# Attention's output projection as three fp32r passes over split operands, with the gated product in place and buffers regrouped

## What was changed

The attention's output weight `wo` is split once into `wo_h` and `wo_l`, and the gated product of each batch into `ZH` and `ZL`; the projection becomes `mm3`. The gated product overwrites `ONA`, the second rotated key overwrites `KS`. To make room, the bias rows move into `be_rows` (rows 2 and 3 there, picked by a second ones matrix), `ZH` and `ZL` take the buffers of the scan layer's input weight, the raw `wo` is loaded late into a routing buffer, and the rows fetched ahead for batches 3 to 7 go to other buffers, with batch 3's fetch released earlier (by `arg_done`).

```diff
-        KS, KC, KSN, V = part(3, T, D), part(4, T, D), part(5, T, D), part(6, T, D)
+        KS, KC, V = part(3, T, D), part(4, T, D), part(6, T, D)
-        ON, ONA, UT, ZT = part(8, T, D), part(9, KD, L), part(10, KD, L), part(11, KD, L)
+        ON, ONA, UT = part(8, T, D), part(9, KD, L), part(10, KD, L)
+        ZH, ZL = win_h, win_l
...
-        thirds = [w[:].rearrange("p k n -> p (k n)").rearrange("p (t d) -> p t d", t=T).bitcast(F32) for w in (win_h, win_l)] + [wout_s[:]]
+        thirds = [wout_s[:], part(5, T, D), part(11, T, D)]
+        wo_raw = XNR[0][:, 0:KD, 0:D]
...
-            sp.dma_start(wo_s[:], wo.rearrange("(k p) n -> p k n", p=P)).then_inc(ld_wo, 16)
...
-            sp.wait_ge(rows_zeroed, 2)
+            sp.wait_ge(rows_zeroed, 1)
...
-            sp.dma_start(rows[0:2, :].bitcast(F32), bias_both[:, NE * D:]).then_inc(rows_in, 16)
-            sp.dma_start(be_rows[0:2, :].bitcast(F32), bias_both[:, 0:NE * D]).then_inc(be_in, 16)
+            sp.dma_start(be_rows[2:4, 0:ROWS_W].bitcast(F32), bias_both[:, NE * D:]).then_inc(rows_in, 16)
+            sp.dma_start(be_rows[0:2, :].bitcast(F32), bias_both[:, 0:NE * D]).then_inc(rows_in, 16)
...
+                if n == 1:
+                    sp.wait_ge(added, 2)
+                    sp.dma_start(wo_raw, wo.rearrange("(k p) n -> p k n", p=P)).then_inc(ld_wo, 16)
...
             def out_products(b):
-                pe.wait_ge(b_z, b * KD + KD)
+                pe.wait_ge(b_zl, b * KD + KD)
                 for h in range(2):
                     for t in (2 * h, 2 * h + 1):
                         acc = GB[4 + h][:, (t % 2) * D:(t % 2 + 1) * D]
-                        for c in range(KD):
-                            pe.matmul(acc, ZT[:, c, t * P:(t + 1) * P], wo_s[:, c, :], start=(c == 0), stop=False)
-                        last = pe.matmul(acc, ones2[:, :], row("bo"), start=False, stop=True)
+                        mm3(pe, acc, [(ZH[:, c, t * P:(t + 1) * P], ZL[:, c, t * P:(t + 1) * P], wo_h[:, c, :], wo_l[:, c, :])
+                                      for c in range(KD)], more=True)
+                        last = pe.matmul(acc, ones_r[:, :], row("bo"), start=False, stop=True)
                     last.then_inc(b_out, 1)
...
+            def z_high(b):
+                for c in range(KD):
+                    act.wait_ge(b_z, b * KD + c + 1)
+                    if c == 0 and after_first(b):
+                        act.wait_ge(b_out, b * 2)
+                    act.activation(ZH[:, c, :], ONA[:, c, :], ACT.Copy).then_inc(b_zh, 1)
...
                 if has1:
                     u_part(b + 1)
-                    if routes:
-                        route_copies(b - 1, 1)
+                z_high(b)
+                if routes and has1:
+                    route_copies(b - 1, 1)
                 if has2:
                     high_part(b + 2, LN_B, b_u, (b + 2) * KD)
...
-            pool.memset(rows[:, :].bitcast(F32), 0.0).then_inc(rows_zeroed, 1)
             pool.memset(be_rows[:, :].bitcast(F32), 0.0).then_inc(rows_zeroed, 1)
...
                 if has4:
-                    if b:
-                        pool.wait_ge(added, b + 2 + 1)
+                    pool.wait_ge(added, b + 2 + 1)
                     fetch(b + 4, 0)
...
-            pool.wait_ge(e_mm, 2 * ROUNDS * PAIRS)
+            pool.wait_ge(arg_done, 1)
             fetch(3, 0)
             fetch(3, 1)
...
-                    dve.tensor_tensor(ZT[:, c, :], UT[:, c, :], ONA[:, c, :], ALU.mult).then_inc(b_z, 1)
+                    dve.tensor_tensor(ONA[:, c, :], UT[:, c, :], ONA[:, c, :], ALU.mult).then_inc(b_z, 1)
+
+            def z_low(b):
+                for c in range(KD):
+                    dve.wait_ge(b_zh, b * KD + c + 1)
+                    dve.tensor_tensor(ZL[:, c, :], ONA[:, c, :], ZH[:, c, :].bitcast(F32), ALU.subtract).then_inc(b_zl, 1)
...
                 if has3:
                     add_choice(b + 3, 1)
                     moments(b + 3, LN_B, added, b + 4)
+                z_low(b)
                 if has2:
                     low_part(b + 2, LN_B)
```

More of the change, by code:

```diff
@@ L75 @@
 CON, CON_W = columns(("ident", P), ("mask", P), ("pos", L), ("before", P), ("expert", NE), ("first", NE),
-                     ("place", B * T), ("tile", TILES))
+                     ("place", B * T), ("tile", TILES), ("row_pairs", 2))
 PAR, PAR_W = columns(("bin", MI), ("dp", MI), ("bp", MI * DS), ("cp", MI * DS), ("bq", KD), ("bu", KD), ("theta", KD),
@@ L93, in shape_constants @@
     c[:, slice(*CON["tile"])] = np.arange(TILES)[None, :]
+    for i in range(2):
+        c[2 * i:2 * i + 2, CON["row_pairs"][0] + i] = 1
     return c
@@ L114, in build @@
         we_h, we_l = sb("we_h", [P, KD, NE * D], F32R), sb("we_l", [P, KD, NE * D], F32R)
-        be_rows, rows = sb("be_rows", [P, NE * D], F32R), sb("rows", [P, ROWS_W], F32R)
+        be_rows = sb("be_rows", [P, NE * D], F32R)
         unused = sb("unused", [2, 1])
-        ones_f, ones2 = sb("ones_f", [P, P]), sb("ones2", [P, P], F32R)
-        wout_s, wo_s = sb("wout_s", [P, MI, D]), sb("wo_s", [P, KD, D])
+        ones_f = sb("ones_f", [2, 1])
+        ones2, ones_r = sb("ones2", [P, P], F32R), sb("ones_r", [P, P], F32R)
+        wout_s = sb("wout_s", [P, MI, D])
+        wo_h, wo_l = sb("wo_h", [P, KD, D], F32R), sb("wo_l", [P, KD, D], F32R)
         bc_s, g_s = sb("bc_s", [P, MI * DS]), sb("g_s", [P, MI])
@@ L219, in build @@
             sem(n) for n in ("win_hi", "win_lo", "wq_hi", "wq_lo", "we_hi", "we_lo"))
-        bias_hi, bias_lo, bias_out, rows_in, be_in, ones_done, bc_done, g_done = (
-            sem(n) for n in ("bias_hi", "bias_lo", "bias_out", "rows_in", "be_in", "ones_done", "bc_done", "g_done"))
+        bias_hi, bias_lo, bias_out, rows_in, ones_done, bc_done, g_done = (
+            sem(n) for n in ("bias_hi", "bias_lo", "bias_out", "rows_in", "ones_done", "bc_done", "g_done"))
         before_done = sem("before_done")
@@ L256, in build @@
         stored = sem("stored")
+        wo_hi, wo_lo, b_zh, b_zl = (sem(n) for n in ("wo_hi", "wo_lo", "b_zh", "b_zl"))
         LN_A, LN_B = 0, 1
@@ L285, in row @@
         def row(name):
-            return rows[:, slice(*ROWS[name])]
+            return be_rows[:, slice(*ROWS[name])]
         def two_tiles(b, h):
@@ L426, in wout_products @@
                         pe.matmul(acc, y[:, m, t * P:(t + 1) * P], wout_s[:, m, :], start=(m == 0), stop=False)
-                    last = pe.matmul(acc, ones2[:, :], row("bout"), start=False, stop=True)
+                    last = pe.matmul(acc, ones_r[:, :], row("bout"), start=False, stop=True)
                 last.then_inc(a_out, 1)
@@ L488, in _ @@
             pe.wait_ge(ld_wout, 16)
-            pe.wait_ge(rows_in, 16)
-            pe.wait_ge(ones_done, 1)
+            pe.wait_ge(rows_in, 32)
+            pe.wait_ge(ones_done, 2)
             pe.wait_ge(before_done, 1)
@@ L589, in _ @@
             pe.wait_ge(we_lo, B)
-            pe.wait_ge(be_in, 16)
             experts(0)
@@ L603, in kv_products @@
                                          wq_h[:, k, D:3 * D], wq_l[:, k, D:3 * D]) for k in range(KD)], more=True)
-                    pe.matmul(GB[t % 2], ones2[:, :], row("bkv"), start=False, stop=True).then_inc(b_kv, 1)
+                    pe.matmul(GB[t % 2], ones_r[:, :], row("bkv"), start=False, stop=True).then_inc(b_kv, 1)
             def feature_products(b, first_col, done):
@@ L629, in outer_products @@
                 for c in range(KD):
-                    for s, kk in enumerate((KC, KSN)):
+                    for s, kk in enumerate((KC, KS)):
                         g = 2 * c + s
@@ L701, in _ @@
             pe.wait_ge(trig_n, 4)
-            pe.wait_ge(ld_wo, 16)
             transposes(0, LN_B)
@@ L708, in _ @@
             transposes(1, LN_B)
+            pe.wait_ge(wo_lo, 1)
             b_body(0, 0, True, True, False, False)
@@ L800, in _ @@
             high_part(1, LN_A, a_win, MI)
-            act.wait_ge(fills_p, 2)
-            act.activation(ones2[:, :], ones_f[:, :], ACT.Copy).then_inc(ones_done, 1)
             act.wait_ge(ld_con, 16)
+            for i, ones in enumerate((ones2, ones_r)):
+                act.activation(ones[:, :], con[:, CON["row_pairs"][0] + i:CON["row_pairs"][0] + i + 1].to_broadcast([P, P]),
+                               ACT.Copy).then_inc(ones_done, 1)
             act.activation(before[:, :], con[:, slice(*CON["before"])], ACT.Copy).then_inc(before_done, 1)
@@ L912, in _ @@
             experts(1)
+            act.wait_ge(ld_wo, 16)
+            act.activation(wo_h[:], wo_raw, ACT.Copy).then_inc(wo_hi, 1)
             def kv_parts(b, tiles):
@@ L942, in affine @@
                     if after_first(b):
-                        act.wait_ge(b_z, b * KD)
+                        act.wait_ge(b_zl, b * KD)
                     act.activation(ONA[:, c, :], TB[c], ACT.Identity, scale=lnw_s[:, c:c + 1],
@@ L1592, in k_parts @@
                     dve.wait_ge(b_outer, b)
```

(13 more changed lines are left out.)

## The computation

```python
qkvu = x @ Wqkvu.T + bqkvu
q, k, v, u = jnp.split(qkvu, 4, axis=-1)
...
out = (out - mu) * jax.lax.rsqrt(var + EPS) * ln_w + ln_b
out = u * out
return out @ Wout.T + bout
```

## Where the time went without the edit

| what | value |
|---|---|
| median of 3 runs | 706.5 us (703.84 to 712.97) |
| profiled execution | 704.15 us, span 702.3 us |
| mean granted clock of TensorE | 0.916 |
| TensorE busy | 582.7 us, 83% of the span |
| VectorE busy | 496.8 us, 71% |
| ScalarE busy | 245.3 us, 35% |
| GpSimd busy | 373.5 us, 53% |
| chain that ended last, by engine | PE 39%, DVE 17%, issue 12%, POOL 10%, DMA 9% |

### Its profile

How to read it: one execution, slowest core, us unless ns; L and a number is a source line. 1 busy time by engine, 2 the same in 40 slices (tenths; PEclk the granted TensorE clock), 3 DMA queues, 4 the chain that set the end, 5 groups by cost and what they waited for, 6 DMA issues and landing times.

```text
span 702.3 us, 13851 instructions
## 1 busy us (share of the span) xinstructions
PE 582.7 (83%) x3728; PEld 520.1 (74%) x3729; DVE 496.8 (71%) x1659; ACT 245.3 (35%) x496; POOL 373.5 (53%) x375
## 2 busy tenths in 40 slices
PE   2799888898898699789999999999986798596840
PEld 2578777786798698678888888898875698595840
DVE  4799899878758757646897787967657648355535
ACT  2543234431243444531341332414121255253420
POOL 3222777658524175242767877542506677777660
PEclk9999999998899999989999999999998899879865
DMA  9430211132587788420112212100301576668769
GB/s 316 137 126 16 76 62 62 53 122 85 156 270 243 232 280 267 157 60 8 54 38 69 76 62 68 54 32 31 108 15 62 161 204 197 196 182 288 234 186 346
DMA packets 61048, 94.69 MB, mean 135 GB/s; under 512 B 9263, under 2 KB 44980, under 8 KB 60983
## 3 DMA queue, kind: packets, MB, share of 16 engines
q1 hardware_dynamic: 41688, 41.68, 19.9%
q0 software_dynamic: 13600, 35.97, 14.9%
q10 hardware_dynamic: 5696, 16.27, 6.4%
HBM read 47.35 MB, written 48.62 MB: 137 GB/s over the span
## 4 chain that ended last, share of the span: by engine, by line
PE 39%; DVE 17%; issue 12%; POOL 10%; DMA 9%; SPq 4%; ACT 4%; ACTq 0%; POOLq 0%; DVEq 0%
POOL slots L1014 5%; PE ps L665 5%; DMA work<-slots 4%; PE ps L447 3%; PE ps L280 3%; PE ps L512 3%; PE ps L525 3%; DMA work<-chosen 3%; PE ps L281 3%; PE ps L282 3%; PE ps L426 3%; PE ps L526 3%; PE ps L527 3%; DVE work L1196 2%; SPq L353 2%
## 5 line engine op out<-in xcount | busy, mean ns | idle before, releaser
L1014 POOL DMA_INDIRECT slots<-XNR,IDX x128 | 141.3, 1104 | 113.0 <-DVE IDX L1291 79.5
L1063 POOL DMA_INDIRECT chosen<-work,DEST x80 | 81.7, 1022 | 30.0 <-issue 17.1
L512 PE MATMUL ps<-con,work 128*128 128x128 f32 x320 | 54.2, 298 | 30.6 <-DMA work<-slots 17.9
L512 PEld LDWEIGHTS ps<-con,work 128*128 128x128 f32 x320 | 39.0, 152 | 36.8 <-issue 23.2
L426 PE MATMUL ps<-wout_s,work 128*128 128x256 f32 x256 | 65.5, 406 | 0.0
L426 PEld LDWEIGHTS ps<-wout_s,work 128*128 128x128 f32 x256 | 50.4, 207 | 7.0
L525 PE MATMUL ps<-we_h,XH 128*128 x160 | 51.4, 321 | 2.3 <-DVE XL L1504 2.3
L844 ACT ACTIVATE work<-ps,GW 128x256 f32<-128x256 f32 x80 | 33.6, 471 | 55.7 <-PE ps L528 30.9
L525 PE MATMUL ps<-we_h,win_h 128*128 x160 | 49.7, 310 | 2.7 <-ACT work L844 2.7
L921 ACT ACTIVATE work<-ps 128x256 f32<-128x256 f32 x32 | 12.3, 384 | 112.3 <-PE ps L633 58.4
L526 PE MATMUL ps<-we_l,XH 128*128 x160 | 47.3, 296 | 0.0
(11 more groups left out here) (209 smaller groups left out, 1726.5 us busy)
## 6 DMA issues: line engine op xcount, KB each, us to landing
work<-slots SPq DMA_DIRECT2D x160, 130.0 KB
results<-work ACTq DMA_DIRECT2D x20, 512.0 KB
slots<-PAD SPq DMA_DIRECT2D x32, 130.0 KB
work<-chosen ACTq DMA_DIRECT2D x4, 1024.0 KB, 7.4
out<-X SPq DMA_DIRECT2D x8, 512.0 KB, 5.6
work<-chosen SPq DMA_DIRECT2D x4, 1024.0 KB, 9.2
X<-x SPq DMA_DIRECT2D x1, 3072.0 KB, 18.8
slots<-PAD POOLq DMA_DIRECT2D x2, 1040.0 KB, 7.4
```

Of the source, the lines that this page charges most:

```text
L512: last = pe.transpose(ET4[j][:, at:at + P], XR[:, 2 * j + v, c * P:(c + 1) * P], ident)
L1014: pool.indirect_dma_start(out=slots[half], out_offset=bass.IndirectOffsetOnAxis(ap=IDX[parity][:, j:j + 1], axis=0), in_=XNR[parity][:, t, ...
L1063: pool.indirect_dma_start(out=chosen[half], out_offset=bass.IndirectOffsetOnAxis(ap=DEST[:, s:s + 1], axis=0), in_=YO[:, s, :], in_offset= ...
```

## Expected

The prediction took the attention stage as a batch-by-batch chain that no single engine fills. It added 3 us over seven batches and 2 in the last, less 1 to 2, to 704 to 706.5 us: 709 us, range 702 to 716.

## Measured

Run time went up by 1.5%.

The changed kernel takes 717.3 us (median of 4 runs, 715.66 to 718.41), the kernel before 706.23 us (703.84 to 712.97): a ratio of 1.0151, 95% interval 1.0117 to 1.0185. That is above the predicted range of 702 to 716 us.

The account below looks back on a forecast made before the run.

Parts of the forecast that it names:

- The passes save about 0.7 us per batch: Output projection on TensorE: six fp32r passes replacing four fp32 instructions save 0.12 us per tile, twice that at the lower clock.
- The copies delay the logits by 1.1 us, and a late batch loses 0.4 us: ScalarE's high-part copies precede the router's copies, delaying logits and projection about 1.1 us; net 0.4 per batch, 3 over seven.
- The last batch loses 2 us: Last batch's projection follows the gated product at once: copy, subtraction and slot work add about 2 us beyond the passes' saving.
- The subtractions mostly fit beside the logits: VectorE's two low-part subtractions per batch, 1.26 us on a layernormed batch, mostly run while TensorE makes the router logits.
- The rival of the lower clock: Longer wait keeps the whole projection at 1.2 GHz: 2.6 us lost in each of eight batches, 727 us; slower given 0.07.
- Start-up fills and the later load may give back 1 or 2 us: At the kernel's start, smaller fills and the output weight's later load may return 1 or 2 us.
- the moved fetch leaves the chain alone: The earlier fetch of batch 3's rows was said to leave the attention chain as it is.

## Afterwards

### Why the prediction was wrong: the split waits in the lists of ScalarE and VectorE

The change multiplies the attention output by its weight in six fp32r passes per tile in place of four plain fp32 instructions. For that it splits the gated product of each batch by two ScalarE copies and two VectorE subtractions, splits the weight once, and regroups buffers. The prediction was 709 us, 702 to 716; the kernel went from 706.23 to 717.3 us.

**The main cause** is the work of the row split on the path ahead of the projection. With the passes kept, the low part left out (the high part taken twice) and TensorE's wait for the weight's low part moved to its first use, the kernel took 700.85 us, 4.5 below the kernel before beside it. With the split and its waits it takes 717.3. In the changed kernel's trace TensorE waits 16.6 us longer for the split and what stands behind it: 7.0 us more for the router's copies, 7.3 us for the low part of the rows, 2.3 us for the low part of the weight, which replaces an older wait of 1.7 us. The attention stage grew by 12.6 us: 2.2 ahead of batch 0's gated product, 4.7 and 2.0 in batches 0 and 1, 1.8 in the five batches behind them, 1.9 from the last batch's gated product to the last residual.

**The passes save about 0.7 us per batch: right.** Four tiles took 4.9 us against 5.7, both with part of the time at the lower clock; over the run the passes alone saved 4.5 us, 0.56 per batch. The Trainium skill's page "TensorE: Matmul & The Clock Gate", section "Back-to-back issue gap", gives the isolated gap of a matmul of 256 columns as 262 cycles at 2.4 GHz, an estimated 0.11 us; the trace agrees with 0.12 us.

**The copies delay the logits by 1.1 us, and a late batch loses 0.4 us: right.** Gated product to logits grew by 1.0 us, and the five periods from batch 2 to batch 7 grew by 0.4 us on average.

**The last batch loses 2 us: right.** Gated product to last residual grew by 1.9 us.

**"The subtractions mostly fit beside the logits", so 0.4 us lost in each batch but the last: this step failed.** It took the late batches for all. Batch 0 has no logits at that place. There ScalarE made the next batch's gate part first (1.27 us), and the low part stood in VectorE's list behind the additions of fetched rows and the moments: the high part was complete at 344.0 us and the subtraction began at 345.10. The projection started 6.1 us after the gated product in place of 1.9. Batch 1 has logits and its low part was ready in time; there the copies put the logits 1.0 us later, as forecast, but the projection also ran at a lower clock than before (5.1 us in place of 4.2). The two periods grew by 4.7 and 2.0 us where 0.4 each was forecast. With the split put right behind the gated product on both engines in these two batches alone, they fell to 26.71 and 30.29 us and the kernel took 713.88 us, 3.4 less. The intervals of the two ratios overlap; what the order does is shown by TensorE's wait in batch 0, 0.71 us in place of 4.11. The Trainium skill's page "Perfetto Trace Analysis", section "Tensor Engine Instruction (MATMUL, LD_WEIGHTS)", says that VectorE and ScalarE work strictly first in, first out; the trace agrees, with 1.1 us between the high part's end and the subtraction's start while VectorE did the work listed ahead.

**The weight's split was left out of the sum.** TensorE waited for it ahead of all of batch 0 although only the projection needs it: 2.3 us, where it had waited 1.7 us for layernormed rows before, and behind that wait the granted clock over ten microseconds was 0.83 where it had been 1.00. The way to batch 0's gated product grew by 2.2 us: 0.6 of longer wait, and 1.6 in the products behind it (7.07 us in place of 5.46). With the wait moved to the first projection, on top of the early split, the clock was 1.00 again and the kernel took 712.36 us; that 1.5 us step is within the overlap of the two intervals, so the trace shows it, and the time alone does not.

**The rival of the lower clock, 2.6 us lost in all eight batches: it came in the first two batches, not in most.** In batches 2 to 5 the granted clock was 0.94 to 0.95 where it had been 0.94. In batch 0 it fell from 1.00 to 0.89 and the projection took 5.7 us in place of 4.1; in batch 1 it fell from 1.00 to 0.94, as it did with the passes alone, so the longer wait is not shown to be the cause there. An estimate from these rows: of the 8.9 us lost up to batch 2's gated product some 4 are the lower clock, 1.6 behind the weight's wait, 1.6 in batch 0's projection and 0.9 in batch 1's. The sum of the forecast has no term for this. The 2.6 us is about what a whole projection loses between the two levels (28 passes of 0.12 or 0.21 us); the late batches of the kernel before already spent most of theirs at the lower one, so for them the price was too high.

**"Start-up fills and the later load may give back 1 or 2 us": failed.** The regrouped buffers with the projection in plain fp32 took 705.4 us against 705.4, ratio 1.0008 (0.9984 to 1.0033). That the moved fetch leaves the chain alone is borne out by the same run.

The 1.9 us by which the profiled execution was late when the attention stage began are not the change's as far as shown: the two kernels with the earlier split are the same up to there, and theirs began at 298.7 and 295.7 us. With the early split and the later weight wait together 7 us remain over the kernel before. In the trace of that kernel TensorE still waits 13.0 us for the router's copies, where it waited 6.5 us before, and 4.1 us for the low part of the rows, 3.2 of them in the last batch. That these make up the 7 us was not tried.

### What to carry to other kernels

Price the operands' preparation before the passes: a cheaper product gains only what its split does not put ahead of it, and here 4.5 us of passes stood against some 15 us more of waits. When work is put into a list that engines follow in order, go through the first, the second and the last iteration as well as the steady one, since what covers it may be missing there. Put a wait where the data is first used: here a wait too early was 0.6 us longer than the one it replaced, and a lower clock behind it cost 1.6 us more.

### What was not expected of the hardware

A slightly longer wait moved TensorE's clock. With 2.31 us of waiting ahead of batch 0's products the granted clock over ten microseconds was 0.83; with 1.71 or 1.72 us at the same place, in the kernel before and in the one whose weight wait stands later, it was 1.00. The 32 fp32 products of the key sums took 4.57 us in the changed kernel's chain where they had taken 3.57 before.

Waits of one length did not lead to one clock. Behind the split with a plain fp32 projection, sixteen logit instructions took 2.16 us in one batch and 3.00 in the next, both after 1.82 us of waiting, and the two periods differed by 1.65 us. So the split and the passes did not add up: 729.51 us for the split alone and 700.85 us for the passes alone, against 717.3 us for both.
